# A look-up kernel whose block scales come by broadcast loads instead of through TensorE

**Trace summary.** How to read it: one execution, slowest core, us unless ns; L and a number is a source line. 1 busy time by engine, 2 the same in 40 slices (tenths; PEclk the granted TensorE clock), 3 DMA queues, 4 the chain that set the end, 5 groups by cost and what they waited for, 6 DMA issues and landing times.

```text
span 91.4 us, 1905 instructions
## 1 busy us (share of the span) xinstructions
PE 78.2 (86%) x779; PEld 37.0 (41%) x779; DVE 76.2 (83%) x131; ACT 58.8 (64%) x48; POOL 4.6 (5%) x11
## 2 busy tenths in 40 slices
PE   5990699795999999999999499999999799998400
PEld 2330697123354444444444244342544355464100
DVE  0064999999999999999969699999999989595850
ACT  0000858279992995637079999999999999901000
POOL 1000139200000000000000000000000000000000
PEclk9999579999999999999999999999999999999975
DMA  0659999999999999999500002808392561947695
GB/s 7 86 224 345 246 428 419 419 423 416 423 423 409 427 427 258 197 229 226 122 4 0 0 11 113 346 0 335 124 396 70 210 249 72 380 183 290 276 402 240
DMA packets 5400, 22.52 MB, mean 246 GB/s; under 512 B 1072, under 2 KB 1328, under 8 KB 3984
## 3 DMA queue, kind: packets, MB, share of 16 engines
q1 hardware_dynamic: 4800, 22.22, 66.9%
q10 hardware_dynamic: 592, 0.18, 0.9%
HBM read 14.01 MB, written 8.39 MB: 245 GB/s over the span
## 4 chain that ended last, share of the span: by engine, by line
PE 57%; DVE 17%; ACT 11%; DMA 6%; issue 3%; ACTq 2%; DVEq 1%
PE ps L514 20%; PE ps L538 12%; PE ps L574 10%; ACT match L266 9%; PE ps L559 8%; DMA ids_sb<-ids 6%; DVE match L400 5%; PE ps L532 5%; DVE x_sb L429 4%; PE ps L551 2%; DVE code L379 2%; ACTq L216 1%; ACT scale_sb L276 1%; DVEq L110 1%; ACTq L284 1%
## 5 line engine op out<-in xcount | busy, mean ns | idle before, releaser
L514 PE MATMUL ps<-match,table 128*32 128x512 bf16 x512 | 31.5, 380 | 3.0 <-ACT match L266 2.3
L266 ACT ACTIVATE match<-code,value,nvalue 128x2048 bf16<-128x2048 uint16 x15 | 31.4, 2094 | 1.7 <-DVE code L379 1.7
L400 DVE TENSOR_SCALAR match<-code,value 128x2048 bf16<-128x2048 uint16 x41 | 30.7, 803 | 0.4
L514 PEld LDWEIGHTS ps<-match,table 128*32 128x32 f16 x512 | 12.6, 96 | 24.4 <-issue 6.4
L429 DVE TENSOR_TENSOR x_sb<-ps,x_sb 128x1024 f32<-128x1024 f32 x16 | 18.8, 1218 | 2.9 <-PE ps L574 2.8
L266 ACT ACTIVATE match<-code,ntop,value 128x2048 bf16<-128x2048 uint16 x8 | 16.8, 2096 | 0.0
L538 PE MATMUL ps<-w_sb,asel 128*128 128x256 f32 x48 | 13.6, 405 | 0.0
L574 PE MATMUL ps<-bxs,m_sb 32*128 32x512 f32 x64 | 10.3, 640 | 0.4 <-ACT m_sb L282 0.4
L538 PEld LDWEIGHTS ps<-w_sb,asel 128*128 128x128 f32 x48 | 8.1, 189 | 5.7 <-issue 4.7
L379 DVE TENSOR_SCALAR code<-words 128x1024 uint16<-128x1024 uint16 x24 | 8.6, 421 | 0.1
L559 PE MATMUL ps<-x_sb,bsel 128*32 128x512 f32 x64 | 8.1, 601 | 0.0
(11 more groups left out here) (51 smaller groups left out, 36.1 us busy)
## 6 DMA issues: line engine op xcount, KB each, us to landing
x_sb<-xT SPq DMA_DIRECT2D x8, 1024.0 KB, 18.1
outT<-x_sb SPq DMA_DIRECT2D x16, 512.0 KB, 2.8
scale_late<-scales SPq DMA_DIRECT2D x4, 512.0 KB, 29.4
words<-packed SPq DMA_DIRECT2D x1, 1024.0 KB, 18.1
words<-packed SPq DMA_DIRECT2D x1, 768.0 KB, 7.8
an_sb<-A SPq DMA_DIRECT2D x1, 512.0 KB, 3.9
bn_sb<-B SPq DMA_DIRECT2D x1, 512.0 KB, 7.2
words<-packed SPq DMA_DIRECT2D x1, 256.0 KB, 5.7
```

Of the source, the lines that this page charges most:

```text
L266: nc.scalar.activation(match[:, slot, j].rearrange("p n q o -> p (n q o)"), code[:, par, half_of].rearrange("p n q u o -> p (n q u o)"), A ...
L400: nc.vector.tensor_scalar(match[:, step % SLOTS_OF_MATCHES, j].rearrange("p n q o -> p (n q o)"), code[:, par, half_of].rearrange("p n q u ...
L514: last = nc.tensor.matmul(ps[t * KK:(t + 1) * KK, W_BANK[slot], :], table[:, j, k, :], columns, start=(j == ORDER[0] and k == 0), stop=(j ...
```

**Starting point.**

| what | before |
|---|---|
| device time, median of 3 | 93.16 us (93.06 to 93.33) |
| profiled execution, its own time | 93.21 us |
| its span | 91.4 us |
| PE busy | 78.2 us (86%) |
| DVE busy | 76.2 us (83%) |
| ACT busy | 58.8 us (64%) |
| POOL busy | 4.6 us (5%) |
| first words, 256 KB: issued, issue to landing | 3.00 us, 5.7 us |
| spreading matmuls, share of the chain that ended last | 1.8% |

**Computes.**

```python
# x (8, 256, 1024) f32; A, B: 8 adapters of rank 16; ids (8,)
Bx  = einsum('bnr,bor->bno', einsum('bni,bri->bnr', x, B[ids]), A[ids])
hi, lo = packed >> 4, packed & 15
W   = centroids[stack([hi, lo], -1).reshape(O, -1)]      # 16 centroids
W   = W * repeat(scales, 64, axis=1)                     # one scale per 64 inputs of a row
out = x + einsum('bsk,ok->bso', Bx, W)
```

**Patch.** All scales are loaded as broadcasts to all 128 partitions, in five pieces that stand between the other loads; one load covers both halves of the partitions. The split into parts, the spreading matmuls, the copies out of PSUM and three idle matmuls ahead of the first look-up are gone. The ids, one load of constants and one of the four loads of centroids are issued by GpSimd. ScalarE also takes its compare of step 0, has its table loaded by an early instruction, and copies Bx and m two steps later in its own order. `add_bx` of two blocks stands in steps 1 and 6 instead of 4 and 5.

```diff
-LOW_ON_ACT = [s for s in range(1, STEPS)]
+LOW_ON_ACT = [s for s in range(STEPS)]
-BX_AT = {1: (0,), 2: (1,), 3: (2,), 4: (3, 4), 5: (5, 6), 6: (7,)}
+BX_AT = {1: (0, 1), 2: (2,), 3: (3,), 4: (4,), 5: (5,), 6: (6, 7)}
+SCALE_PIECES = [(0, 2), (2, 4), (4, 8), (8, 12), (12, STEPS)]
...
+        scale_sb = sb("scale_sb", [P, STEPS, SUB * OQ], F32)
...
+        def load_scales(queue, piece):
+            u0, u1 = SCALE_PIECES[piece]
+            width = SUB * OQ
+            queue.dma_start(scale_sb[:, u0:u1, :].rearrange("p s n -> p (s n)"),
+                            bass.AP(scales.tensor, u0 * width, [[STEPS * width, 2], [0, P // 2], [1, (u1 - u0) * width]])
+                            ).then_inc(s_sc[piece], 16)
...
-            load_scales(sp, (0, 1, 2))
+            load_scales(sp, 0)
             load_words(sp, 1)
-            for c in range(4):
+            load_scales(sp, 1)
+            for c in range(3):
+                load_x(c)
+            load_scales(sp, 2)
+            for c in range(3, 5):
                 load_x(c)
             load_words(sp, 2)
-            for c in range(4, CH):
+            for c in range(5, CH):
                 load_x(c)
-            load_late_scales(sp, 2)
-            load_late_scales(sp, 3)
+            load_scales(sp, 3)
+            load_scales(sp, 4)
...
-            load_centroids(act, (2, 3))
-            act.dma_start(ids_sb[:, :], ids.partition_broadcast(P)).then_inc(s_ids, 16)
-            act.dma_start(con[:, C_ADAPTER:NCONST], consts[:, C_ADAPTER:NCONST]).then_inc(s_sides, 16)
...
+            load_centroids(act, (2,), s_cent)
+            act.wait_ge(s_zeros, 1)
+            nc.scalar.activation(early[:, :], zeros[:, 0:1], ACT.Relu)
...
-                if step:
-                    copy_scales(step - 1)
                 if on_act(step, HIGH):
                     compare(step, HIGH)
+                if step == max(BX_AT) + SLOTS_OF_MATCHES:
+                    act.wait_ge(s_own, 1)
+                    act.wait_ge(s_bx, 1)
+                    for b in range(BPG):
+                        nc.scalar.activation(bxs[:, b * SEQ:(b + 1) * SEQ], ps[:, BX_BANK, b * SEQ:(b + 1) * SEQ],
+                                             ACT.Copy, scale=own[:, b:b + 1]).then_inc(s_bxs, 1)
+                if step % ST == SLOTS_OF_MATCHES and step > ST:
+                    copy_m(step // ST - 1)
...
             nc.gpsimd.memset(zeros[:, :], 0.0).then_inc(s_zeros, 1)
+            load_centroids(pool, (3,), s_cent_last)
+            pool.dma_start(ids_sb[:, :], ids.partition_broadcast(P)).then_inc(s_ids, 16)
+            pool.dma_start(con[:, C_ADAPTER:NCONST], consts[:, C_ADAPTER:NCONST]).then_inc(s_sides, 16)
...
-                if step < SPREAD:
-                    dve.wait_ge(s_scp, step + 1)
-                    by = scale_sb[:, slot, :]
-                else:
-                    dve.wait_ge(s_late[(step - SPREAD) // ST], 32)
-                    by = scale_late[:, step - SPREAD, :]
+                dve.wait_ge(s_sc[[step < last for _, last in SCALE_PIECES].index(True)], 16)
+                by = scale_sb[:, step, :]
...
-            warm_up(KEEP_WARM)
             pe.wait_ge(s_table, 1)
             for step in range(STEPS):
                 look_up(step)
-                if step == 0:
-                    spread_scales(0)
-                else:
+                if step:
                     project(step - 1)
-                if step + 1 < SPREAD:
-                    spread_scales(step + 1)
```

More of the change, by code:

```diff
@@ L55 @@
 OH = OQ // 2
-SPREAD = 2 * ST
+SCALE_PIECES = [(0, 2), (2, 4), (4, 8), (8, 12), (12, STEPS)]
 Y_AT = {8: (0,), 9: (1,), 10: (2,), 11: (3,), 13: (4,), 14: (5,), 15: (6,)}
 WARM_UP = 16
-KEEP_WARM = 3
 XP = 3
 STACKED = QTS - 1
-SR = 2 * STEPS
 SLOTS = P // RANK
@@ L157, in build @@
         table = sb("table", [P, CPG, PARTS, KK], F16)
+        early = sb("early", [P, 1], F32)
         zeros = sb("zeros", [P, P], BF16)
@@ L167, in build @@
         s_con, s_ids, s_cent, s_b, s_a = sem("consts_in"), sem("ids_in"), sem("cent_in"), sem("b_in"), sem("a_in")
+        s_cent_last = sem("last_group_cent_in")
         s_pk = [sem(f"packed_in{n}") for n in range(3)]
[L169 to L173, removed]
+        s_sc = [sem(f"scales_in{n}") for n in range(len(SCALE_PIECES))]
         s_x = [sem(f"x_in{c}") for c in range(CH)]
@@ L209, in load_words, with load_centroids @@
                             .broadcast_to([KK, GROUPS, u1 - u0, WORDS])).then_inc(s_pk[piece], 16)
-        def load_centroids(queue, groups):
+        def load_centroids(queue, groups, done):
             place = lambda c: c // CPG * KK * CPG + c % CPG
@@ L216, in load_centroids @@
                 queue.dma_start(cent_sb[g:P:GROUPS, :].rearrange("p (h l) -> p h l", l=2),
[L217 to L228, removed]
+                                bass.AP(cent.tensor, low, [[CPG, KK], [high - low, 2], [1, 2]])).then_inc(done, 16)
+        def load_scales(queue, piece):
[4 more added lines that the diff above has]
+                            ).then_inc(s_sc[piece], 16)
         @block.sync
@@ L233, in load_x @@
                 sp.dma_start(x_sb[:, c, :], xT[c * P:(c + 1) * P, :]).then_inc(s_x[c], 16)
-            load_centroids(sp, (0, 1))
+            load_centroids(sp, (0, 1), s_cent)
             sp.dma_start(an_sb[:, :], A).then_inc(s_a, 16)
@@ L268, in compare @@
                                      bias=plus, scale=times).then_inc(s_act_match, 1)
[L270 to L276, removed]
             def copy_m(qt, first=0, last=OQ, steps=ST):
@@ L320, in _ @@
                                          ACT.Copy).then_inc(s_bsel, 1)
[L321 to L328, removed]
             copy_m(QTS - 1, 0, OH, ST // 2)
@@ L344, in _ @@
             nc.gpsimd.tensor_tensor(own[:, :], own_sums[:, 0, :], own_sums[:, 1, :], ALU.add).then_inc(s_own, 1)
[L346 to L350, removed]
             pool.wait_ge(s_chosen, 1)
@@ L355, in _ @@
                                     .broadcast_to([P, CPG, PARTS, KK]), ALU.mult).then_inc(s_table, 1)
[L356 to L359, removed]
         @block.vector
@@ L409, in scale @@
                     dve.wait_ge(s_m, step - 1)
-                if step < SPREAD:
-                    dve.wait_ge(s_scp, step + 1)
-                    by = scale_sb[:, slot, :]
-                else:
-                    dve.wait_ge(s_late[(step - SPREAD) // ST], 32)
-                    by = scale_late[:, step - SPREAD, :]
+                dve.wait_ge(s_sc[[step < last for _, last in SCALE_PIECES].index(True)], 16)
+                by = scale_sb[:, step, :]
                 if step >= SPLIT:
-                    real, h = SPLIT - SPREAD + 2 * slot, (step - SPLIT) // 2
-                    by = scale_late[:, real:real + 2, :].rearrange("p w (u o) -> p (w u) o", u=SUB)[:, :, h * OH:(h + 1) * OH]
+                    real, h = SPLIT + 2 * slot, (step - SPLIT) // 2
+                    by = scale_sb[:, real:real + 2, :].rearrange("p w (u o) -> p (w u) o", u=SUB)[:, :, h * OH:(h + 1) * OH]
                     nc.vector.tensor_tensor(w_sb[:, slot, :].rearrange("p (t o) -> p t o", o=OH),
@@ L434, in _ @@
             mants = mant[:, :].unsqueeze(1).broadcast_to([P, NMU, CPG])
-            dve.wait_ge(s_cent, 16 * GROUPS)
+            dve.wait_ge(s_cent, 16 * (GROUPS - 1))
+            dve.wait_ge(s_cent_last, 16)
             stage(nc.vector.tensor_scalar(ipow[:, :].bitcast(I32), cent_sb[:, :].bitcast(I32), 0x7F800000, 0x7F800000,
@@ L540, in project @@
                 last.then_inc(s_m, 1)
-            def spread_scales(step):
-                if step == 0:
[L545 to L552, removed]
             def add_bx(c):
```

**Estimate beforehand.** VectorE was taken to bound the kernel, with TensorE close behind. Gains of 1.2, 2.2 and 1.5 us (sum 4.9) less 0.5 us of load waits gave net 4.4 us: 88.7 us predicted, between 86.9 and 91.0.

**Outcome.** Run time went up by 62.9%.

| what | before | after |
|---|---|---|
| device time, median of 4 runs | 93.22 us | 152.98 us (150.99 to 153.43) |
| ratio to before | | 1.629, 95% interval 1.613 to 1.645 |
| span of the profiled execution | 91.4 us | 150.9 us |
| PE, DVE, ACT busy | 78.2, 76.2, 58.8 us | 83.6, 74.2, 54.2 us |

The ratio is taken from the fast runs, which after the change are 150.99 and 152.69 us; the other two were over 1.5% above the fastest.

A forecast was written before the change was run, and what follows sets the result against it.

The forecast's parts named there:

- The step that failed first: Loading: two megabytes of scales ahead of x, about 4.5 us at 420 GB/s, counted as 0.5 us of waits.
- The strongest slower way that I named: Scales delay each x by 4.5 us, TensorE waits every step, ids 2 us late: 94.5 us; chance of slower 0.04.
- The second miss: Scale loading: loads over all partitions may spread better over the engines than the half loads did; 0.5 us of waits.
- The start: Before the first look-ups: ids sooner on GpSimd's queue, 1.2 us gained; six compares in about 4.7 us, 2.2 us gained.
- The wait of ScalarE for the last Bx: ScalarE waits 3.37 us before copying Bx and beginning two compares; copying two steps later gains about 1.5 us.
- The step that failed last: Whole kernel: gains of 1.2, 2.2 and 1.5 us sum to 4.9; against them only loading, 0.5 us; net 4.4 us.

**Why the prediction was wrong.**

The main cause: each scale load now reads two rows of DRAM, 64 times each, as one transfer whose outermost dimension is two, and two of the 16 DMA engines carry it. The trace shows a DMA share of 0.12 and 52 GB/s for 40 us while scales are loaded. With each load cut in two again, one for each half of the partitions, and nothing else touched the kernel took 100.7 us instead of 153.0; with the single load kept but its outermost dimension made 16, 101.0 us; with 4, 123.1 us (one run) and 105 GB/s. Joining just the two late pairs of loads in the old kernel raised it from 93.0 to 97.4 us (one run). The bytes written, the order of the loads and GpSimd's queue are unchanged in the first three and are not the cause.

The Trainium skill, "DMA: Bandwidth & Descriptors", section "Rules for kernel authors", says that an outermost dimension smaller than 16 confines a transfer to at most that many engines, and advises to put one that is a multiple of 16, best the 128 partitions, outermost. These traces agree for 2 (share 0.12), 4 (0.26) and 16 (1.02), and show that with 16 all engines work but at half the rate, 225 GB/s.

Point by point:

- The step that failed first: I let two megabytes of scales pass ahead of x at the 420 GB/s of the page, 4.5 us (2.1 MB at that rate are 5.0), softened to 0.5 us of waits because a load over all partitions may spread better over the engines and x is asked for at most one step ahead. It spread over two engines. The last x came at 88.8 us instead of 39, and TensorE waited 40.9 us for x. The form of the load was in the diff, and I priced it by the rate of differently shaped loads.
- The strongest slower way that I named, each x late by 4.5 us and 94.5 us in all, had the right victim and kept the wrong rate.
- The second miss lies in the same term. Even on 16 engines, broadcasts over 64 partitions move at 205 to 225 GB/s; the kernel before had such a stretch too, 9 us at 224 GB/s with all engines busy. I hoped for better than these half loads but priced nothing for the case that their rate stayed. Put ahead of x it costs 6.5 us: 100.7 us with half loads against 94.2 us when one row goes to all 128 partitions at 408 to 429 GB/s (that kernel leaves out the scales of the other half).
- The start: 1.2 us from ids that come sooner, with the landing of the first words as the next limit, and 2.2 us from one compare fewer and a free GpSimd were forecast. The compares start 1.96 us earlier and take 2.91 us less, 4.9 us in all: right in kind, under-sized. The words landed at 7.8 us and held nothing up. Which part of the faster compares (0.68 us each, 1.00 before) is GpSimd's was not measured by itself.
- The wait of ScalarE for the last Bx before it copies it, 1.5 us of gain forecast: the wait is gone. With most scale loads left out the first result comes 6.9 us earlier than before.
- The step that failed last: a sum of gains with nothing against it but loading. The edit that frees ScalarE from the Bx copy also puts the copy of m two steps later, behind three compares of 2 us each, where ScalarE is busy without a gap (46 to 60 us with most scale loads left out). TensorE waits 4.8 us for it there and 2.0 us for the next copy of m; after the first wait it runs 6.7 us at 0.57 of its clock, which costs 2.7 us more on the matmuls in them. The kernel before has no wait for this copy at either place, and its clock is 1.00 from 53 to 60 us, where it projects after the first copy. The 6.9 us are gone: 94.4 us without most of the scale loads, against 93.0 before. That these waits use up the lead is read from the trace; it was not tested by putting the copy back.

So of 60 us, 52 are the two engines, 6.5 the half rate, and 1 what is left when a lead of 7 us is used up behind them, as far as the trace shows by the late m copy.

**What to carry to other kernels.**

Before joining two transfers into one, look at which dimension comes outermost in it: a count of two there was two engines here, for loads of half a megabyte and of one. The DMA share tells it at a glance: 0.12 with work queued was two of 16 engines. A share of 1.0 at half the usual GB/s is another fault, here one that went away with all 128 partitions outermost. When an engine's copies are moved later in its own order, check them at the place where that engine is saturated and not where it has slack, and for each reader: the copy that frees a PSUM bank is wanted at a step's end, the one that only feeds a result can wait.

**What the runs showed of the hardware.**

- Broadcast loads over 64 partitions, or over 16 groups of eight, ran at 205 to 225 GB/s with all 16 engines busy; one over 128 partitions, from a single row, at 408 to 429 GB/s. In the latter 128 partitions read one row, so repeated reads of a row are not what halves the rate; the packets of 8 KB took 312 ns at the median there and 587 in the late scales of the kernel before. The Trainium skill, "DMA: Bandwidth & Descriptors", section "The descriptor swizzle", lays a 128-partition transfer out so that each engine writes one port of SBUF, engine 0 the partitions 0 to 3 and 32 to 35. If a load in 16 groups gives engine 0 the partitions from 0 and engine 4 those from 32, the two would meet at one port; the rates fit that, and no run here shows the ports.
- A load on few engines held up loads behind it that use all 16. In the kernel after, SyncE stood 15.56 us in issuing one x, where the longest such issue was 0.61 us before the change and 4.4 us with one row for all 128 partitions (chain of waits: start, us, what):

```profile
23.63 15.56 SPq L219
...
61.62 46.52 DMA scale_sb<-scales
```

- While scales and x load side by side, the engines are slower than the 26 GB/s that they make with the scales alone. With an outermost dimension of 4, the four that carry the scales made about 19 GB/s each in the first 48 us (an estimate, from what was left to them afterwards), and all 16 together 245 GB/s at a share of 0.91. In the kernel after, 8 KB packets took 309 ns where scales went alone and a median of 500 to 560 ns where x went beside them. Why is open.
- Small loads on GpSimd's queue were quick here, though the loads beside them differ too: the ids landed 3.2 us after issue, against 5.1 us on ScalarE's before, and the 68.5 KB of constants 4.4 against 5.5 us.
